# Low parts, turns and the last weighing rearranged where a wide tile ends

**Trace summary.** How to read it: one execution, slowest core, us unless ns; L and a number is a source line. 1 busy time by engine, 2 the same in 40 slices (tenths; PEclk the granted TensorE clock), 3 DMA queues, 4 the chain that set the end, 5 groups by cost and what they waited for, 6 DMA issues and landing times.

```text
span 1766.1 us, 29379 instructions
## 1 busy us (share of the span) xinstructions
PE 1690.8 (96%) x9224; PEld 854.2 (48%) x9224; DVE 1330.6 (75%) x3369; ACT 1134.5 (64%) x2463; POOL 592.3 (34%) x1042
## 2 busy tenths in 40 slices
PE   4589999999999999999999999999999999999998
PEld 3345555544544445545454455545454444554444
DVE  5677887767778787777868778777878867777764
ACT  5676676656667566656657566666756667666653
POOL 1223333333333233333323333333333333243320
PEclk9899999999999999999999999999999999999999
DMA  9338877878878787985869978886887877898785
GB/s 263 82 69 147 152 136 145 152 131 151 151 128 157 142 151 142 161 154 114 154 129 157 168 134 150 142 148 126 151 154 142 156 140 143 146 156 143 141 154 111
DMA packets 911879, 255.07 MB, mean 144 GB/s; under 512 B 897385, under 2 KB 899947, under 8 KB 911339
## 3 DMA queue, kind: packets, MB, share of 16 engines
q1 hardware_dynamic: 902336, 235.29, 75.0%
q10 hardware_dynamic: 8938, 15.80, 3.1%
q0 software_dynamic: 448, 2.10, 0.6%
HBM read 20.32 MB, written 8.39 MB: 16 GB/s over the span
## 4 chain that ended last, share of the span: by engine, by line
PE 82%; ACT 4%; DMA 4%; issue 4%; DVE 3%; SPq 1%; POOL 1%; ACTq 0%; DVEq 0%; POOLq 0%
PE bank L572 6%; PE bank L570 6%; PE bank L569 6%; PE bank L571 6%; PE bank L602 6%; PE bank L604 6%; PE bank L603 6%; PE bank L639 5%; PE bank L641 5%; PE bank L640 5%; PE bank L581 3%; DMA FT<-F 3%; PE bank L574 2%; PE bank L375 2%; PE bank L376 1%
## 5 line engine op out<-in xcount | busy, mean ns | idle before, releaser
L901 ACT ACTIVATE P<-P,nm 128x512 f32<-128x512 f32 (+7 forms) x512 | 394.9, 772 | 431.6 <-DVE nm L1302 429.3
L1302 DVE CUSTOM_DVE_ANT_0 P<-bank,mask,neg 128x512 f32<-128x512 f32 (+7 forms) x512 | 402.6, 815 | 268.1 <-PE bank L581 161.7
L1513 POOL TENSOR_SCALAR sn<-sm 128x1 f32<-128x1 f32 x512 | 218.2, 426 | 972.1 <-ACT P L901 961.7
L896 ACT ACTIVATE F<-P,rc 128x512 f16<-128x512 f32 (+7 forms) x512 | 384.5, 766 | 128.1 <-DVE rc L1310 109.0
L1316 DVE SCALAR_TENSOR_TENSOR F<-P,rc,F 128x512 f16<-128x512 f32 (+7 forms) x512 | 408.9, 809 | 0.0
L572 PE MATMUL bank<-K,Q 128*128 128x512 f16 (+3 forms) x760 | 248.5, 327 | 0.0
L570 PE MATMUL bank<-K,Q 128*128 128x512 f16 (+3 forms) x760 | 248.5, 327 | 0.0
L569 PE MATMUL bank<-K,Q 128*128 128x512 f16 (+3 forms) x760 | 248.4, 327 | 0.0
L571 PE MATMUL bank<-K,Q 128*128 128x512 f16 (+3 forms) x760 | 248.4, 327 | 0.0
L602 PE MATMUL bank<-FT,V 128*128 128x512 f16 x568 | 217.6, 383 | 18.7 <-DMA FT<-F 15.4
L603 PE MATMUL bank<-FT,V 128*128 128x512 f16 x568 | 216.5, 381 | 0.0
(11 more groups left out here) (210 smaller groups left out, 2672.4 us busy)
## 6 DMA issues: line engine op xcount, KB each, us to landing
out<-X ACTq DMA_DIRECT2D x31, 256.0 KB, 3.6
X<-in_x ACTq DMA_DIRECT2D x28, 256.0 KB, 3.6
FT<-F SPq DMA_TRANSPOSE x352, 4.2
wo<-in_Wo SPq DMA_DIRECT2D x4, 1024.0 KB, 9.3
V<-CC SPq DMA_DIRECT2D x32, 64.0 KB, 2.7
Q<-QS SPq DMA_TRANSPOSE x128, 4.0
X<-in_x SPq DMA_DIRECT2D x4, 256.0 KB, 7.6
ua<-in_Wq_up SPq DMA_DIRECT2D x1, 1024.0 KB, 10.0
```

Of the source, the lines that this page charges most:

```text
L896: return e.eng.activation(dst, src, ACT.Copy, scale=scale)
L901: e.eng.activation(m.P[:, u % 4, 0:w], m.P[:, u % 4, 0:w], ACT.Exp, bias=m.nm[:, u % 8:u % 8 + 1], scale=-1.0, accum_out=m.sm[:, u % 8:u % ...
L1302: e.eng.tensor_tensor_reduce(out=m.P[:, u % 4, 0:w], in0=m.pS[u % 2][:, off:off + w], in1=m.mask[:, 1024 - w:1024], scale=m.neg[:, :], sca ...
```

**Starting point.**

- median of three runs: 1772.89 us (1771.02 to 1774.01)
- profiled execution, its time: 1767.9 us
- its span: 1766.1 us
- PE busy: 1690.8 us (96%)
- DVE busy: 1330.6 us (75%)
- ACT busy: 1134.5 us (64%)
- PE's share of the chain that ended last: 82%
- granted clock of TensorE: 0.99

**Task.**

```python
xn = layernorm(x)                                   # x [4, 1024, 512]
cq = rms_norm(xn @ Wq_down)                         # 192
ckv = rms_norm(xn @ Wkv_down)                       # 128
q = concat(cq @ Wq_up, rope(cq @ Wq_pe))            # 16 heads, 128 + 64
k, v = split(ckv @ Wkv_up)                          # 8 heads, 128 + 128, each used by two query heads
k = concat(k, rope(rms_norm(xn @ Wk_pe)))           # 128 + 64
attn = softmax(causal(q @ k.T * 192 ** -0.5))
y = (attn @ v) @ Wo
out = x + y + ternary(xn) @ (ternary(weight) + rram_variation).T
```

**Patch.** The nine steps that end a wide tile (i of 4 or more) with a narrow one behind it, and the last step of all, are called early. For an early step the low parts are made, and their turns issued, within the half step of their high parts, and `values_hi` of that step of the loop goes behind the second high part. The last step's probabilities are turned into FTL, which lies over the folded query weights WM, and wait for the last `up` instead of for an earlier step's weighing. That step is weighed by `weigh`, four heads at once, and `weigh_pair` is gone. On ScalarE the layer norm of a coming tile (`norm`, `x_hi`) moves behind the high parts in its half step of every tile.

```diff
+def turned_at(m, n, lo, hi):
+    return m.FTL[:, lo:hi] if n == N - 1 else m.FT[:, FT_AT[n] * 1024 + lo:FT_AT[n] * 1024 + hi]
...
+def early(n):
+    return halved(where(n)[1]) and (n == N - 1 or not halved(where(n + 1)[1]))
...
+        self.FTL = over("FTL", "WM", 0, [128, 8192], F16)
...
     def weigh(n, j):
...
-        at = FT_AT[n] * 1024
-        ft = m.FT[:, at:at + 1024 * (i + 1)].rearrange("p (h c q) -> p h c q", h=4, q=128)
+        ft = turned_at(m, n, 0, 1024 * (i + 1)).rearrange("p (h c q) -> p h c q", h=4, q=128)
...
-    def weigh_pair(n, p):
...
         if n == N - 3:
-            weigh_pair(N - 1, 0)
-            weigh_pair(N - 1, 1)
+            for j in range(where(N - 1)[1] + 1):
+                weigh(N - 1, j)
...
@@ scalar_attention
-            elif t + LEAD < T and (g, p) == (1, 1):
-                tiles.norm(t + LEAD)
-                tiles.x_hi(t + LEAD)
...
             if u < 4 * N:
                 scaled_hi(u)
-            if u == 4 * N - 2:
+                if p and not early(n + AHEAD):
+                    values_hi(n)
                 scaled_hi(u + 1)
-            if p:
+            if p and (u >= 4 * N or early(n + AHEAD)):
                 values_hi(n)
-            if u < 4 * N - 2:
-                scaled_hi(u + 1)
+            if t + LEAD < T and (g, p) == (1, 1):
+                tiles.norm(t + LEAD)
+                tiles.x_hi(t + LEAD)
...
@@ vector_attention
-            if u == 4 * N:
-                scaled_lo(u - 2)
-                scaled_lo(u - 1)
...
-            if u < 4 * N:
+            behind = u < 4 * N and not early((u - 1) // 4)
+            if behind:
                 scaled_lo(u - 2)
             if wide:
                 inverse(u)
-            if u == 4 * N - 2:
-                inverse(u + 1)
             if p == 0 and n + 2 * AHEAD < N:
                 queries.rotate(n + 2 * AHEAD)
+            if behind:
+                scaled_lo(u - 1)
             if u < 4 * N:
-                scaled_lo(u - 1)
                 if not wide:
                     inverse(u)
-                if u < 4 * N - 2:
-                    inverse(u + 1)
+                inverse(u + 1)
             if p and n + 2 * AHEAD < N:
                 queries.queries_lo(n + 2 * AHEAD)
+            if u < 4 * N and early(u // 4):
+                scaled_lo(u)
+                scaled_lo(u + 1)
...
@@ turn_probabilities
-        if FT_OVER[n] is not None:
+        if n == N - 1:
+            e.wait_ge(s.up, N)
+        elif FT_OVER[n] is not None:
             e.wait_ge(s.pv, JBASE[FT_OVER[n] + 1])
...
@@ sync_attention
-            if u <= 4 * N:
+            if u < 4 * N and not early((u - 1) // 4):
                 turn_probabilities(u - 2)
                 turn_probabilities(u - 1)
+            if u < 4 * N and early(u // 4):
+                turn_probabilities(u)
+                turn_probabilities(u + 1)
```

More of the change, by code:

```diff
@@ L604, in weigh @@
         e.eng.matmul(o, V[:, 1, :], hi, start=False, stop=(j == i)).then_inc(s.pv, 1)
-    def weigh_pair(n, p):
[L608 to L621, removed]
-            if p:
-                op.then_inc(s.pv, 1)
     def combine(n, p):
@@ L1638, in turn_probabilities @@
         w = 128 * (where(n)[1] + 1)
-        at, end = FT_AT[n] * 1024 + h * 2 * w, end + 2 * w
+        at, end = h * 2 * w, end + 2 * w
         e.wait_ge(s.fh, u + 1)
         e.wait_ge(s.fl, u + 1)
-        if FT_OVER[n] is not None:
+        if n == N - 1:
+            e.wait_ge(s.up, N)
+        elif FT_OVER[n] is not None:
             e.wait_ge(s.pv, JBASE[FT_OVER[n] + 1])
-        e.eng.dma_start_transpose(out=m.FT[:, at:at + end].rearrange("p (c q) -> p c q", q=128),
+        e.eng.dma_start_transpose(out=turned_at(m, n, at, at + end).rearrange("p (c q) -> p c q", q=128),
                                   in_=m.F[:, slot, 0:end]).then_inc(s.ft_in[slot], 16)
```

**Forecast.** TensorE was taken to bound the kernel, with only its idle time to be won. 15 us less 9 plus 0.5, some 6 us off 1772.9, gave 1767 us, with a range of 1760 to 1774.

**Effect.** New time over old: 0.9973, so close to no change.

| | before | after |
|---|---|---|
| median of 18 runs each, taken side by side | 1772.96 us (1770.53 to 1779.56) | 1769.31 us (1765.29 to 1771.87) |
| ratio | | 0.9973, 95% interval 0.9963 to 0.9983 |
| profiled execution, its time | 1767.9 us | 1769.41 us |
| its span | 1766.1 us | 1767.6 us |

The change is 0.27% faster, some 4.8 us by the means of the 18 runs (1773.73 and 1768.96 us); the medians lie 3.65 us apart. The two profiled executions do not show this: the one after is 1.5 us longer, because the one before is 5 us under the median of its kernel.

What follows compares the result with a forecast made beforehand.

Steps and rivals of the forecast that it cites:

- The waits for turned probabilities go: At the nine tile boundaries, TensorE's waits for turned probabilities vanish as low parts come some 2 us earlier: about 15 us won.
- The combination waits for the values' low part: At each boundary, VectorE's two early low parts delay the values' low part: 0.5 to 1.3 us, 9 us in all lost.
- Nothing but these 9 us is given back: Over the whole kernel, the sum's only loss is the combination's wait at the boundaries, 9 us.
- Moving the layer norm counts nothing: On ScalarE, moving the layer norm behind the high parts changes an order only: nothing counted.
- The end wins 0.5 us: At the last step, turned data land 2 to 3 us sooner, but the whole last weighing follows: 0.5 us won.
- The strongest way to the other side: At boundaries, VectorE's extra low parts make TensorE wait 2 us or more each, 20 against 15 us: 1778 us; slower, chance 0.13.

**Why the prediction came out as it did.**

The time lay in the predicted range, 1769.3 us against 1767, and the direction was right. But this took luck: the sum priced the removed waits too low and left out a new wait, two errors that offset each other, and it counted nothing for a move of the layer norm on which the whole gain hangs.

**What caused the gain.** The kernel with the change at the nine tile boundaries, the layer norm moved and the old end has a ratio of 0.9970 (0.9958 to 0.9982), so the boundaries with that move make the gain. What they win is TensorE's clock more than its idle time. In the old order TensorE stands idle there for the turned probabilities, 15.0, 20.6 and 16.8 us in three traces, and its clock then falls to half in some places, which costs a further 3.4, 8.5 and 5.1 us. With the change these waits are gone and others stand in their place, 10.3 us for the low part of the values and 8.4 us for the turned queries. That is 18.7 us, and 19.4 us in a second trace with the new boundaries, so the idle time did not shrink, but in neither of these two traces does the clock fall at a boundary. The timed runs agree: their mean granted clock is 0.9874 before (29 runs), 0.9907 with the new boundaries alone on the same chip (11 runs) and 0.9908 after (18 runs). That is 22.4, 16.4 and 16.2 us of full clock missing over the span, and the difference of some 6 us is enough for the measured 4.8 us. Three stretches without a boundary (118.3, 178.8 and 82.4 us) are alike in all kernels.

The traces alone do not give the size. The nine stretches around the boundaries take 506.8 us on average in the three traces with old boundaries and 505.4 us in the two with new ones, but two of the three old ones come from executions 4 to 5 us under their kernel's median. Why two shorter waits leave the clock up where one longer one does not was not tested by itself.

**The waits for turned probabilities go: right; that they are worth 15 us: mis-sized.** The waits at the nine boundaries, 15.0 of the 15.4 us counted, fell to none. But the figure came from one execution that was 5 us under its kernel's median. A second trace of the same kernel, from an execution 4 us over its median, had 20.6 us of them, with single waits of 3.29, 3.67 and 3.57 us where the first had 1.44, 1.94 and 1.38. The prediction also counted a wait only as idle time. Behind the waits of 2.00 and 2.09 us in the first trace the granted clock went to 0.50, 1.2 GHz, and each fall cost a further 1.7 us; the second trace has five, 8.5 us. The Trainium skill, in "TensorE: Matmul & The Clock Gate", section "HAM oscillation — how this bites in real kernels", tells of matmuls that start cold again after each wait for a DMA, with a penalty of half the throttled time. The trace agrees on the penalty, 1.7 us lost in some 3.4 us at half clock, but here only some of the waits had a fall.

**The combination waits for the values' low part, 0.5 to 1.3 us a boundary, 9 us in all: right in kind, a little small.** The trace has 1.47, 0.90 and 1.05 us by the width of the narrow tile, 10.3 us in all; the 1.47 us, at three boundaries, lie above the range. The reading that gave it was that the values' low part ended at 1199.14 and the first matmul of the combination began at 1199.20.

**Nothing but these 9 us is given back: wrong, and this is the main step that failed.** The sum has no other loss. The prediction followed the early turns to TensorE and not to what stands behind them in SyncE's order. The turn of the coming queries, issued at 1199.12 before, was issued at 1204.12 after, behind the early turns, and TensorE waited 8.4 us for it, in a place where it had not waited before. With only this order changed, the turn of the queries ahead of the early turns, the waits for the queries vanished and the ratio went from 0.9973 to 0.9931.

**Moving the layer norm counts nothing: wrong.** With everything else of the change kept and the layer norm in its old place, the ratio is 1.0021 (1.0009 to 1.0033), slower than the kernel before. Its 1.43 us of ScalarE stand ahead of the high parts just where the chain of high part, low part and values' low part has no slack, and the waits for the values' low part at the boundaries grow from 10.3 to 23.1 us, with six falls of the clock. The move is worth 0.0048 in the ratio, 8.5 us, more than the whole gain. What it does without the early low parts, no run shows.

**The end wins 0.5 us: right.** Over the last three steps the old end takes 30.5 and 30.7 us in the two traces of the kernel before, the new one 30.0 and 30.1 in the trace after and in that of the end alone. Two further traces, one of each end, took 32.5 and 31.7 us with a fall of the clock there. The landing comes 3.0 us sooner, and a weighing of 5.2 us instead of 2.6 us stands behind it. Timed, the new end alone has 0.9985 (0.9971 to 0.9999), which allows 0.5 us and more.

**The strongest way to the other side** priced VectorE's delay at 2 us or more a boundary. The idle time after the change is 18.7 / 9 = 2.1 us a boundary, so that price was reached, though nearly half of it by SyncE's order and not by VectorE's. It did not make the kernel slower because what it replaces was dearer than the 15 us counted, by the clock that falls behind those waits, and in two of the three traces by longer waits.

**Two waits in a row are not two separate prices.** With the values' low part put ahead of two maximums the waits for it fell from 10.3 to 2.8 us, as worked out, and the kernel became no faster than the old one (1.0003, 0.9985 to 1.0021), because the waits for the turned queries rose from 8.4 to 20.2 us and the clock fell again at three boundaries.

Still open is why turns land earlier in one execution than in another; no run varied that by itself.

**What to carry to other kernels.**

When a transfer is issued earlier, look at what it now stands ahead of in its own queue, and when its landing is needed: here that was 8.4 us, and a changed order of one turn gave it back. Price a wait of TensorE with the clock behind it, by the granted clock in fine slices, not by its idle time alone, and compare the mean granted clock of many timed runs, here 0.9874 against 0.9908, where two traces disagree with the times. Take a second trace of the kernel before when the profiled execution lies well off the median, and where two waits follow each other, remove the later one first, as here that for the queries, or the idle time only moves there.

**What the runs showed of the hardware.**

- The granted clock fell to half at boundaries with waits of 2.00 to 4.57 us, in some cases before the wait was over. A stretch at half clock lasted 3.4 us and cost 1.7 us. At two boundaries of the run with the values' low part first it lasted 6.8 us, 1.4 and 2.1 us of it within the wait. In two traces the clock also fell once around the last weighing, at waits of 2.87 and 2.17 us. A fall was not a fixed outcome of a wait: in the second trace of the kernel before 2.00 us had a fall and 2.05 us had none, and with the layer norm in its old place 2.93 us had one and 2.94 us had none.
- Stretches without such waits repeat to 0.1 us from trace to trace. The two spans of the same kernel differ by 9.6 us, and at the nine boundaries alone they differ by 29.1 - 18.4 = 10.7 us, all of it waits for transposing DMAs and the clock behind them. (The first trace took 1.3 us longer over its last stores.)
- Four turns of one head each at the widest tile kept SyncE's queue for 11.42 us, 2.9 us each on average (1.7 to 4.4 us), more than twice the 1.3 us of the low part of such a head on VectorE. So what is issued behind a row of turns is late by more than the work that the turns wait for.
